# Output bias moved into the adapter stack, outputs copied out by ScalarE: two chained adapter layers on one core

## The chip, the cores and the metric

One NeuronCore of a Trainium2 chip runs the whole kernel. The metric is the device time of one execution in microseconds (us); the median over a few executions is compared.

## The reference

Eight sequences of 128 tokens (`B = 8`, `S = 128`, `D = 512`) go through two layers in float32. Each layer is a conditioned projection followed by a routed low-rank mixture, added to its input:

```python
# layer 0
c   = x @ W.T + bias + 0.5 * (x @ A[label]) @ Bl.T            # rank 32, 5 labels
e   = argmax(c @ route.T)                                     # 1 of 8 experts
x   = x + top_logit * ((c @ A_e.T) @ B_e.T)                   # rank 16
# layer 1
c   = x @ W + (x @ A[label]) @ B[label]                       # rank 16, 16 adapters
p   = softmax(c @ router.T); keep the best 2 of 8, renormalised
out = x + c @ W_base.T + b_base + 2.0 * sum_e p_e * ((c @ A_e.T) @ B_e.T)
```

`b_base`, 512 values added to every output row, is what the change is about.

## The kernel before

**Composition.** Layer 1's two projections are multiplied together ahead of the tokens. `m1` (512 x 648) holds, for each input feature, 128 expert-A columns, 8 router columns (together `SIDE = 136`) and 512 output columns; its diagonal carries the residual. The low-rank correction of each sequence is composed in the same way: `g1` = B[label] times the same right-hand side. Products in float32 are split into a high and a low part (`PASSES`: high*high, high*low, low*high), so each product is three matmuls.

**The correction stack.** For sequence b, `g1_stack[:, b, :]` has 128 partitions, 16 ranks times `SLOTS = 8` slots. Slots 0, 1 and 2 of each rank hold the rows of the three passes, slots 3 to 7 hold zeros. The token side `u1` has the same order (128 tokens, 16 ranks, 8 slots). `u1` is turned by TensorE (`turn_u1`), copied by ScalarE to `u1_t`, and multiplied with the stack by `adapt_side1` (columns 0 to 392: the scores and half of the outputs) and `adapt_base1` (the other 256).

**Pairs.** After the preparation, sequences run in four pairs p = 0 to 3, sides 0 and 1, sequence t = 2p + side. The stages of layer 1 of pair p are interleaved by hand with those of layer 0 of pair q = p + 1. Each engine's program is one fixed list. TensorE's, from the middle of a pair on, is

```python
adapt_side1(p, 0); base1(p, 0, early); adapt0(q, 0); adapt0(q, 1); side1(p, 1)
turn_gated1(p, 0); base1(p, 0, late); turn_u1(p, 1); turn_gated0(q, 0); turn_gated0(q, 1)
adapt_base1(p, 0); ffn1(p, 0); adapt_side1(p, 1); base1(p, 1, early); ffn0(q); base1(p, 1, late)
```

The products of one sequence gather in two PSUM banks, `acc[t % 2]`, and for the last sequence, t = 7, in `layer0`. So `side1(p, 1)` of pairs 1 and 2 may write only once the outputs of sequence t - 2 have left the same banks: `pe.wait_ge(y_ready, t - 1)` (line 458).

**Outputs.** `sum_y` on VectorE (lines 834 to 848) adds the accumulator and `b_base_all`, a copy of the bias on all 128 partitions, into `y`. In pairs 1 and 2, `sum_y(p - 1, 1)` stands just ahead of `route1(p, 0)`, the top-2 routing. `exp1` on ScalarE (line 660) takes the second result of `route1`. The last sequence leaves in two halves. SP's queue stores each output as its semaphore rises (line 265).

**Loads.** All DMAs are issued on SP, in program order: layer 0 weights, labels, the first two of four `cat1_w1` chunks with x of pair 0 between them, then reads of the labels into registers, gathers, the other chunks, the rest of `cat1_w1` (line 237), `exp_b`, and so on. The broadcast of `b_base` to 128 partitions is at line 246.

Of the kernel before, what the change touches and what calls it, by code (L numbers as in the profile page):

```python
# [12 lines left out]
P = 128  # L13
# [5 lines left out]
def adaln_ffn_kernel(nc, x_turned, labels, w0_cat0, lora_a0, exp_b, cat1_w1, lora1, b_base, out):  # L19
# [30 lines left out]
    SCALE_FFN1 = 32.0 / 16  # L50

    SLOTS = P // R1
    U1 = len(PASSES)


    NW = NCAT + D
# [4 lines left out]
    with ExitStack() as ctx:  # L61
# [11 lines left out]
        w0_cat0_n = sb("w0_cat0_n", [P, KC, D + SIDE + U0])  # L73
        exp_b_n = sb("exp_b_n", [ER, 2, D])
        cat1_w1_n = sb("cat1_w1_n", [P, KC, NW])
        b_base_all = sb("b_base_all", [P, D])
        labels_n = sb("labels_n", [1, 2, B], I32)
        lora_a0_g = sb("lora_a0_g", [P, B, KC, R0])
        lora1_g = sb("lora1_g", [P, B, 2, KC, R1])
# [63 lines left out]
        def base_part(t):  # L143
# [10 lines left out]
        a0_gathered = [sem(f"a0_gathered_{p}") for p in range(PAIRS)]  # L154
        const_step, m0_copied, a0_placed, a1_high, a1_placed, zeroed = (
            sem(n) for n in ("const_step", "m0_copied", "a0_placed", "a1_high", "a1_placed", "zeroed"))
        g1_stacked = [sem(f"g1_stacked_{n}") for n in range(len(BLOCKS))]
        cat1_w1_high, cat1_w1_low, lora_b1_high, lora_b1_low, exp_b0_high, exp_b0_low, exp_b1_high, exp_b1_low = (
            sem(n) for n in ("cat1_w1_high", "cat1_w1_low", "lora_b1_high", "lora_b1_low", "exp_b0_high", "exp_b0_low",
# [7 lines left out]
                             "x1_high", "x1_low"))  # L167
        side_scored, u1_high, u1_low, u1t_filled, u1t_copied, l1_ready = (
            sem(n) for n in ("side_scored", "u1_high", "u1_low", "u1t_filled", "u1t_copied", "l1_ready"))
        below_ready, expo_ready, gated1_ready, gated1t_filled, gated1t_high, gated1t_low, y_filled, y_ready, dve_step = (  # L170
            sem(n) for n in ("below_ready", "expo_ready", "gated1_ready", "gated1t_filled", "gated1t_high", "gated1t_low",
                             "y_filled", "y_ready", "dve_step"))

# [26 lines left out]
        @block.sync  # L202
        def _(sp):
            def load_x(q):

                if q >= 2:
                    sp.wait_ge(x1_summed, 2 * (q - 1))
                sp.dma_start(x_t[q % 2][:, :, :, :], x_turned[q]).then_inc(x_loaded[q % 2], 16)

            def load_cat1_w1(k):  # L210
                sp.dma_start(cat1_w1_n[:, k, 0:NFIRST], cat1_w1[:, k, 0:NFIRST]).then_inc(cat1_w1_in[k], 16)

            for k in range(KC):
                sp.dma_start(w0_cat0_n[:, k, :], w0_cat0[:, k, :]).then_inc(w0_cat0_in[k], 16)
                if k == 0:
                    sp.dma_start(labels_n[0:1, :, :], labels.rearrange("(a l) b -> a l b", a=1)).then_inc(labels_in, 16)
            load_cat1_w1(0)
            load_x(0)
            load_cat1_w1(1)


            sp.wait_ge(labels_in, 16)
            _, named0 = nc.values_load_multi_w_load_instructions(
                labels_n[0:1, 0, :], engines=(mybir.EngineType.SP,), min_val=0, max_val=L0 - 1)
            _, named1 = nc.values_load_multi_w_load_instructions(
                labels_n[0:1, 1, :], engines=(mybir.EngineType.SP,), min_val=0, max_val=L1 - 1)

            def gather_a0(b):
                sp.dma_start(lora_a0_g[:, b:b + 1, :, :],
                             lora_a0[bass.ds(named0[b], 1)].rearrange("a p c r -> p a c r")  # L230
                             ).then_inc(a0_gathered[b // 2], 16)

            gather_a0(0)
            gather_a0(1)
            for k in range(2, KC):
                load_cat1_w1(k)
            sp.dma_start(cat1_w1_n[:, :, NFIRST:NW], cat1_w1[:, :, NFIRST:NW]).then_inc(w1_rest_in, 16)
            sp.dma_start(exp_b_n[:, :, :], exp_b).then_inc(exp_b_in, 16)
            for b in range(B):
                sp.dma_start(lora1_g[:, b:b + 1, :, :, :],  # L240
                             lora1[bass.ds(named1[b], 1)].rearrange("a p m c r -> p a m c r")
                             ).then_inc(lora1_gathered, 16)
            load_x(1)
            for b in range(2, B):
                gather_a0(b)
            sp.dma_start(b_base_all[:, :], b_base.rearrange("(a n) -> a n", a=1).to_broadcast([P, D])).then_inc(b_base_in, 16)

            load_x(2)


            sp.wait_ge(zeroed, Z_G1_STACK)
            for k, (a, b) in enumerate(BLOCKS):
                sp.wait_ge(*low_of(F_G1 + k))
                for n, (_, part) in enumerate(PASSES):
                    sp.dma_start(g1_stack[n:P:SLOTS, :, a:b].bitcast(F32), g1[part][:, a:b].bitcast(F32)
                                 ).then_inc(g1_stacked[k], 16)
            for p in range(PAIRS):
                if p + 3 < PAIRS:
                    load_x(p + 3)
                for side in range(2):  # L260
                    t = 2 * p + side

                    for a, b in ((0, HB), (HB, D)) if t == B - 1 else ((0, D),):
                        sp.wait_ge(y_ready, t + 1 + a // HB)
                        sp.dma_start(out[t, :, a:b], y[:, y_slot(t), a:b]).then_inc(stored[side], 16)
            sp.wait_ge(stored[0], 16 * PAIRS)
            sp.wait_ge(stored[1], 16 * (PAIRS + 1))
# [3 lines left out]
        def _(pool):  # L271
# [13 lines left out]
            pool.wait_ge(zeroed, Z_U0)  # L285
            pool.memset(u0[:, :, R0:U0], 1.0).then_inc(const_step, 1)
            pool.memset(u1[:, :, :, :].bitcast(F32), 0.0).then_inc(zeroed, 1)
            pool.memset(g1_stack[:, :, :].bitcast(F32), 0.0).then_inc(zeroed, 1)

            def place_a0(t, side):  # L290
# [55 lines left out]
        def _(pe):  # L346
# [174 lines left out]
            score0(0, 1)  # L521
            multiply_first_w1(1)
            pe.wait_ge(const_step, 6)
            turn_u0(0, 0)
            turn_u0(0, 1)
            multiply_first_w1(2)
# [23 lines left out]
            for p in range(PAIRS - 1):  # L550
# [9 lines left out]
                else:  # L560

                    pe.wait_ge(*low_of(F_M1[3][1]))
                    side1(p, 1, early)
                    pe.wait_ge(g1_stacked[0], 16 * len(PASSES))
                turn_u0(q, 0)
                turn_u0(q, 1)
                adapt_side1(p, 0)
# [48 lines left out]
        def _(act):  # L616
# [31 lines left out]
            def high_u1(p, side):  # L648
                act.wait_ge(side_scored, 2 * p + side + 1)
                at = U1_AT[side]  # L650
                copy(u1[:, side, :, 0:U1 - 1], acc_of(2 * p + side)[:, at:at + R1].unsqueeze(2).to_broadcast([P, R1, U1 - 1])
                     ).then_inc(u1_high, 1)

            def copy_u1t(p, side):
                act.wait_ge(u1t_filled, 2 * p + side + 1)
# [6 lines left out]
            def high_gated1(p, side):  # L662
                act.wait_ge(gated1t_filled, 2 * p + side + 1)
                copy(gated1_t[HIGH][:, side, :], bank_gated1[:, side * P:(side + 1) * P]).then_inc(gated1t_high, 1)

            def high_first(k):
                act.wait_ge(cat1_w1_in[k], 16)
                copy(cat1_w1_s[HIGH][:, k, 0:NFIRST], cat1_w1_n[:, k, 0:NFIRST]).then_inc(cat1_w1_high, 1)

            high_first(0)  # L670
            filled(F_M0)
            copy(m0[0][:, 0:KC - 1, 0:SIDE], blocks(F_M0, KC - 1, SIDE)).then_inc(prep_high, 1)
            filled(F_M0_G0)
# [33 lines left out]
            for p in range(PAIRS - 1):  # L707
# [7 lines left out]
                copy_u0t(q, 0)  # L715
                copy_u0t(q, 1)
                exp1(p, 0)
                high_u1(p, 1)
                high_gated1(p, 0)
                copy_u1t(p, 1)  # L720
                high_gated0(q, 0)
                high_gated0(q, 1)
                high_x1(q, 0)
                high_x1(q, 1)
                exp1(p, 1)
# [2 lines left out]
            high_gated1(p - 1, 1)  # L728
            copy_u1t(p, 0)
            exp1(p, 0)  # L730
            high_u1(p, 1)
            copy_u1t(p, 1)
            high_gated1(p, 0)
            exp1(p, 1)
            high_gated1(p, 1)


        @block.vector
        def _(dve):
# [61 lines left out]
            def low_u1(p, side):  # L801
                dve.wait_ge(u1_high, 2 * p + side + 1)
                at = U1_AT[side]
                low(u1[:, side, :, U1 - 1], acc_of(2 * p + side)[:, at:at + R1], u1[:, side, :, 0]).then_inc(u1_low, 1)

            def route1(p, side):
                t = 2 * p + side
# [23 lines left out]
                low(gated1_t[LOW][:, side, :], bank_gated1[:, side * P:(side + 1) * P], gated1_t[HIGH][:, side, :]  # L831
                    ).then_inc(gated1t_low, 1)

            def sum_y(p, side):
                t = 2 * p + side
                if t == B - 1:

                    for h in range(2):
                        dve.wait_ge(y_filled, t + 1 + h)
                        dve.tensor_tensor(y[:, y_slot(t), h * HB:(h + 1) * HB], base_part(t)[:, h, :],  # L840
                                          b_base_all[:, h * HB:(h + 1) * HB], ALU.add).then_inc(y_ready, 1)
                    return
                dve.wait_ge(y_filled, t + 1)
                if p > 0:

                    dve.wait_ge(stored[side], 16 * p)
                dve.tensor_tensor(y[:, side, :].rearrange("p (a b) -> p a b", a=2), base_part(t),  # L847
                                  b_base_all[:, :].rearrange("p (a b) -> p a b", a=2), ALU.add).then_inc(y_ready, 1)

            low_w1(0, 0, 0, NFIRST)  # L850
            dve.wait_ge(*high_of(F_M0_G0))
            dve.tensor_copy(m0[1][:, :, 0:SIDE], m0[0][:, :, 0:SIDE]).then_inc(m0_copied, 1)
            for k in range(1, KC):
# [26 lines left out]
                                     ).then_inc(exp_b1_low, 1)  # L880
            sum_m1(3, 0)
            sum_m1(3, 1)
            dve.wait_ge(b_base_in, 16)
            for p in range(PAIRS - 1):
                q = p + 1
                low_u1(p, 0)
                if p > 0:
                    low_gated1(p - 1, 1)
                    sum_y(p - 1, 1)
                route1(p, 0)  # L890
                route0(q, 0)
                route0(q, 1)
# [1 line left out]
                low_gated1(p, 0)  # L894
                low_gated0(q, 0)
                low_gated0(q, 1)
                sum_y(p, 0)
                sum_x1(q, 0)
                sum_x1(q, 1)
                low_x1(q, 0)  # L900
# [6 lines left out]
            low_u1(p, 1)  # L907
            low_gated1(p, 0)
            route1(p, 1)
            sum_y(p - 1, 1)  # L910
            low_gated1(p, 1)
            sum_y(p, 0)
            sum_y(p, 1)


# [57 lines left out]
```

## Time and profile before

| | |
|---|---|
| time, median of 3 | 97.14 us (97.13 to 97.64) |
| the profiled execution's own time | 97.27 us |
| its span in the profile | 95.2 us |
| TensorE matmul busy | 86.7 us (91%) |
| VectorE busy | 53.5 us (56%) |
| ScalarE busy | 29.9 us (31%) |
| GpSimd busy | 23.1 us (24%) |
| TensorE clock granted | full from the first slice on, but for the end |

The profile counts from the start of the span; some 2.1 us of the execution's time lie outside it. Busy shares are averages over the preparation (to about 37 us), the pairs (to about 80 us) and the tail. PE is TensorE's matmul, PEld its weight load, DVE VectorE, ACT ScalarE, POOL GpSimd, SPq the DMA-issuing SP queue. The profile drops numbers from buffer names and shortens some: `u` is `u0` or `u1`, `gated` is `gated0` or `gated1`, `cat_w_n` is `cat1_w1_n`, `layer` is the PSUM tensor `layer0`. Most operations are recorded by a helper, so a line such as L356 or L621 covers many places of the program; the tile and the time tell them apart.

### The profile page before, as it was taken

To read this page: it belongs to the slowest core of one execution; us is meant where nothing else is said; L and a number is where in the kernel's file an instruction comes from. 1 tells how busy PE (TensorE), PEld (TensorE's weight loads), DVE (VectorE), ACT (ScalarE), POOL (GpSimd) and SP (SyncE) were. 2 spreads that over 40 slices of the span, in tenths; PEclk is the share of its full clock that TensorE was granted. 3 is DMA by queue.
4 is the path that set the end of the run, shared out by engine and by line. 5 is a ranking of instruction groups with operands and counts; after the bars stand their busy time and mean duration, and the time that the engine had idled before them with its cause. 6 is when DMAs were issued, how large, how long until landed. Compare 5 with 4: busy or idle time off the path is not lost.

```text
span 95.2 us, 1667 instructions
## 1 busy us (share of the span) xinstructions
PE 86.7 (91%) x576; PEld 83.4 (88%) x576; DVE 53.5 (56%) x187; ACT 29.9 (31%) x86; POOL 23.1 (24%) x47
## 2 busy tenths in 40 slices
PE   0399999999999999998999999999999999998950
PEld 0399999999989999996899999999999999997830
DVE  0000438448679643118659648659648689653880
ACT  5001454472547512332205230405230305222110
POOL 7992020029656822704000100400010200000000
PEclk9999999999999999999999999999999999999996
DMA  2989599996400639600001803020002002000036
GB/s 32 303 302 413 199 264 359 359 304 169 103 0 0 220 95 222 109 0 3 0 0 34 292 8 111 6 77 33 0 0 110 7 34 76 0 0 3 0 116 214
DMA packets 7018, 10.90 MB, mean 114 GB/s; under 512 B 738, under 2 KB 4322, under 8 KB 7010
## 3 DMA queue, kind: packets, MB, share of 16 engines
q1 hardware_dynamic: 7010, 10.80, 36.7%
q8 instruction: 4, 0.07, 0.3%
q14 instruction: 4, 0.03, 0.1%
HBM read 7.70 MB, written 2.10 MB: 103 GB/s over the span
## 4 chain that ended last, share of the span: by engine, by line
PE 75%; DVE 13%; DMA 3%; ACT 3%; issue 1%; DVEq 0%
PE acc L356 42%; PE layer L424 10%; PE layer L388 6%; PE layer L356 3%; DMA w_cat_n<-in_w_cat_dram 3%; PE bank_x_u L356 2%; PE bank_gated L388 2%; PE bank_x_u L348 2%; PE layer L348 2%; PE layer L434 1%; DVE m_f L769 1%; PE acc L488 1%; DVE gated L780 1%; DVE lora_b_s L744 1%; DVE gated L823 1%
## 5 line engine op out<-in xcount | busy, mean ns | idle before, releaser
L356 PE MATMUL acc<-m_b,x_t 128*128 128x408 f32 x84 | 18.0, 357 | 0.0
L356 PE MATMUL acc<-cat_w_s 128*128 128x392 f32 (+1 forms) x96 | 15.6, 315 | 0.0
L356 PEld LDWEIGHTS acc<-m_b,x_t 128*128 128x128 f32 x84 | 15.0, 188 | 0.3 <-issue 0.2
L356 PEld LDWEIGHTS acc<-cat_w_s 128*128 128x128 f32 x96 | 14.7, 189 | 0.2 <-issue 0.2
L744 DVE TENSOR_TENSOR cat_w_s<-cat_w_n,cat_w_s 128x904 fp32r<-128x904 f32 (+1 forms) x5 | 5.6, 1125 | 13.5 <-ACT cat_w_s L621 13.5
L356 PE MATMUL acc<-m_a,x_t 128*128 128x256 f32 x84 | 12.2, 285 | 0.0
L356 PEld LDWEIGHTS acc<-m_a,x_t 128*128 128x128 f32 x84 | 11.2, 190 | 0.1
L424 PE MATMUL layer<-m,x_t 128*128 128x168 f32 x64 | 10.3, 306 | 0.0
L388 PE MATMUL layer<-w_cat_n 128*128 128x136 f32 x24 | 6.5, 422 | 3.9 <-DMA w_cat_n<-in_w_cat_dram 3.9
L304 POOL CAST m_b<-lora_g 128x64 fp32r<-128x64 f32 x8 | 2.4, 294 | 31.1 <-PE acc L356 31.1
L388 PEld LDWEIGHTS layer<-w_cat_n 128*128 128x128 f32 x24 | 6.0, 329 | 3.9 <-DMA w_cat_n<-in_w_cat_dram 3.9
L424 PEld LDWEIGHTS layer<-m,x_t 128*128 128x128 f32 x64 | 9.3, 189 | 0.0
L621 ACT ACTIVATE x_t<-x_f 128x512 fp32r<-128x512 f32 x8 | 5.0, 632 | 7.9 <-DVE x_f L792 7.6
L621 ACT ACTIVATE cat_w_s<-cat_w_n 128x904 fp32r<-128x904 f32 (+1 forms) x5 | 4.9, 976 | 7.7 <-DMA cat_w_n<-in_cat_w_dram 7.7
L847 DVE TENSOR_TENSOR y<-acc,b_base_all 128x512 f32<-128x512 f32 x7 | 4.8, 688 | 3.0 <-PE acc L356 2.7
L356 PE MATMUL acc<-exp_b_s,gated_t 128*128 128x256 f32 x42 | 6.4, 287 | 0.0
L310 POOL TENSOR_TENSOR m_b<-m_f,m_b 128x392 fp32r<-128x392 f32 x4 | 4.1, 1036 | 6.8 <-ACT m_b L621 6.8
L744 DVE TENSOR_TENSOR x_t<-x_f,x_t 128x512 fp32r<-128x512 f32 x8 | 5.7, 726 | 0.1
L356 PEld LDWEIGHTS acc<-exp_b_s,gated_t 128*128 128x128 f32 x42 | 5.5, 189 | 0.0
L769 DVE TENSOR_TENSOR m_f<-acc,diag 128x392 f32<-128x392 f32 (+1 forms) x8 | 3.8, 487 | 2.9 <-PE acc L356 2.9
L621 ACT ACTIVATE u<-acc 128x32 fp32r<-128x32 f32 x7 | 1.4, 201 | 10.5 <-PE acc L356 10.5
L621 ACT ACTIVATE m_b<-m_f 128x392 fp32r<-128x392 f32 x4 | 2.1, 533 | 7.4 <-DVE m_f L769 7.4
(97 smaller groups left out, 136.8 us busy)
## 6 DMA issues: line engine op xcount, KB each, us to landing
x_t<-in_x_turned_dram SPq DMA_DIRECT2D x4, 512.0 KB, 4.6
cat_w_n<-in_cat_w_dram SPq DMA_DIRECT2D x4, 452.0 KB, 5.3
out_dram<-y SPq DMA_DIRECT2D x7, 256.0 KB, 2.0
w_cat_n<-in_w_cat_dram SPq DMA_DIRECT2D x4, 340.5 KB, 4.2
g_stack<-g SPq DMA_DIRECT2D x3, 196.0 KB, 3.3
lora_a_g<-in_lora_a_dram SPq DMA_DIRECT2D x8, 64.0 KB, 2.6
cat_w_n<-in_cat_w_dram SPq DMA_DIRECT2D x1, 512.0 KB, 7.0
exp_b_n<-in_exp_b_dram SPq DMA_DIRECT2D x1, 512.0 KB, 7.6
```

The costliest lines, as they stand in the source:

```text
L304: pool.tensor_copy(m1_b[HIGH][:, :, at:at + R1], src).then_inc(a1_high, 1)
L310: return pool.tensor_tensor(dst, exact, high.bitcast(F32), ALU.subtract)
L348: return pe.matmul(dst, src, ident[:, :], start=start, stop=True, is_transpose=True, skip_group_check=True)
L356: last = pe.matmul(dst, left[a], right[b], start=start and n == 0, stop=stop and n == 2, skip_group_check=True)
L388: last = pe.matmul(bank[:, at:at + SIDE], w0_cat0_n[:, k, c:D:KC], side0, start=k == 0 and at == 0, stop=k == KC - 1, skip_group_check=True)
L424: last = pe.matmul(bank_l0[side][:, 0:N0], x_t[q % 2][:, c, side, :], m0[side][:, c, :], start=c == 0, stop=c == KC - 1, skip_group_check= ...
L434: pe.matmul(bank_l0[side][:, 0:SIDE], u0_t[:, side, :], g0[:, :], start=False, stop=True, skip_group_check=True).then_inc(l0_ready, 1)
L488: pe.matmul(acc_of(2 * p + side)[:, at:at + NB], u1_t[:, side, :], g1_stack[:, 2 * p + side, 0:NB], start=False, stop=False, skip_group_ch ...
L621: return act.activation(dst, src, ACT.Copy, **more)
L744: return dve.tensor_tensor(dst, exact, high.bitcast(F32), ALU.subtract)
L769: dve.tensor_tensor(m1_f[:, c % 2, a:b], banks[BANK_OF[F_M1[c][n]]][:, 0:b - a], diag[:, at + a:at + b], ALU.add).then_inc(prep_low, 1)
L847: dve.tensor_tensor(y[:, side, :].rearrange("p (a b) -> p a b", a=2), base_part(t), b_base_all[:, :].rearrange("p (a b) -> p a b", a=2), A ...
```

## The change

The bias becomes two more rows of the correction stack, in slots that held zeros. The three passes move to slots 1, 2 and 5; slots 0 and 4 of rank 0 hold the high and the low part of `b_base` on the output columns, and the token side is 1.0 there. The same `adapt_side1` and `adapt_base1` matmuls then add the bias. `b_base` is loaded as one row, near the head of SP's list, and split by ScalarE and VectorE on one partition; two DMAs spread the two parts over the eight sequences of the stack. The outputs leave by plain copies on ScalarE, but for the second half of the last sequence, which VectorE copies. `sum_y` and the broadcast load go.

```diff
-    U1 = len(PASSES)
+    PASS_SLOT = (1, 2, 5)
+    BIAS_SLOT = (0, 4)
...
-        b_base_all = sb("b_base_all", [P, D])
+        b_base_n = sb("b_base_n", [1, D])
+        b_base_s = [sb(f"b_base_s{h}", [1, D], F32R) for h in range(2)]
...
             load_cat1_w1(0)
             load_x(0)
+            sp.dma_start(b_base_n[:, :], b_base.rearrange("(a n) -> a n", a=1)).then_inc(b_base_in, 16)
             load_cat1_w1(1)
...
-            sp.dma_start(b_base_all[:, :], b_base.rearrange("(a n) -> a n", a=1).to_broadcast([P, D])).then_inc(b_base_in, 16)
-
             load_x(2)
             sp.wait_ge(zeroed, Z_G1_STACK)
+            for h, ready in enumerate((b_base_high, b_base_low)):
+                sp.wait_ge(ready, 1)
+                sp.dma_start(g1_stack[BIAS_SLOT[h]:BIAS_SLOT[h] + 1, :, SIDE:NCAT].bitcast(F32),
+                             b_base_s[h][:, :].bitcast(F32).unsqueeze(1).to_broadcast([1, B, D])
+                             ).then_inc(bias_stacked, 16)
...
-                        sp.wait_ge(y_ready, t + 1 + a // HB)
+                        if a == 0:
+                            sp.wait_ge(y_ready, t + 1)
+                        else:
+                            sp.wait_ge(last_y_ready, 1)
...
             pool.memset(u1[:, :, :, :].bitcast(F32), 0.0).then_inc(zeroed, 1)
+            pool.wait_ge(zeroed, Z_U1)
+            for at in BIAS_SLOT:
+                pool.memset(u1[:, :, 0:1, at:at + 1].bitcast(F32), 1.0).then_inc(ones_set, 1)
             pool.memset(g1_stack[:, :, :].bitcast(F32), 0.0).then_inc(zeroed, 1)
...
+            def copy_y(p, side):                       # ScalarE
+                t = 2 * p + side
+                if t == B - 1:
+                    act.wait_ge(y_filled, t + 1)
+                    copy(y[:, y_slot(t), 0:HB], base_part(t)[:, 0, :]).then_inc(y_ready, 1)
+                    return
+                act.wait_ge(y_filled, t + 1)
+                if p > 0:
+                    act.wait_ge(stored[side], 16 * p)
+                copy(y[:, side, :].rearrange("p (a b) -> p a b", a=2), base_part(t)).then_inc(y_ready, 1)
...
             high_first(0)
+            act.wait_ge(b_base_in, 16)
+            copy(b_base_s[HIGH][:, :], b_base_n[:, :]).then_inc(b_base_high, 1)
             filled(F_M0)
...
                 exp1(p, 0)
+                if p > 0:
+                    copy_y(p - 1, 1)
                 high_u1(p, 1)
...
                 high_gated0(q, 1)
+                copy_y(p, 0)
                 high_x1(q, 0)
...
             exp1(p, 0)
+            copy_y(p - 1, 1)
             high_u1(p, 1)
...
             high_gated1(p, 1)
+            copy_y(p, 0)
+            copy_y(p, 1)
...
+            def copy_last_y():                         # VectorE
+                t = B - 1
+                dve.wait_ge(y_filled, t + 2)
+                dve.tensor_copy(y[:, y_slot(t), HB:D], base_part(t)[:, 1, :]).then_inc(last_y_ready, 1)
...
             low_w1(0, 0, 0, NFIRST)
+            dve.wait_ge(b_base_high, 1)
+            low(b_base_s[LOW][:, :], b_base_n[:, :], b_base_s[HIGH][:, :]).then_inc(b_base_low, 1)
...
                 if p > 0:
                     low_gated1(p - 1, 1)
-                    sum_y(p - 1, 1)
                 route1(p, 0)
...
-                sum_y(p, 0)
                 sum_x1(q, 0)
...
             route1(p, 1)
-            sum_y(p - 1, 1)
             low_gated1(p, 1)
-            sum_y(p, 0)
-            sum_y(p, 1)
+            copy_last_y()
```

TensorE also waits for the ones ahead of `turn_u0(0, 0)` and for `bias_stacked` ahead of the first `adapt_side1`.

## Rows read from the trace of the kernel before

**Rows 1.** The page: span, and busy time of TensorE.
```profile
span 95.2 us, 1667 instructions
...
PE 86.7 (91%) x576; PEld 83.4 (88%) x576; DVE 53.5 (56%) x187; ACT 29.9 (31%) x86; POOL 23.1 (24%) x47
```

**Rows 2.** ScalarE's groups by shape: busy us, mean ns, idle before.
```profile
L621 ACT ACTIVATE x_t<-x_f 128x512 fp32r<-128x512 f32 x8 | 5.0, 632 | 7.9 <-DVE x_f L792 7.6
...
L621 ACT ACTIVATE g<-acc 128x392 fp32r<-128x392 f32 x1 | 0.5, 480 | 0.0
L621 ACT ACTIVATE g<-acc 128x256 fp32r<-128x256 f32 x1 | 0.4, 378 | 0.0
```

**Rows 3.** Timeline of pair 1 around `adapt_side1(1, 0)`: start us, us, what.
```profile
56.19 0.43 PE L488 MATMUL acc<-g_stack,u_t 128*128 128x392 f32 x1
56.25 0.69 DVE L847 TENSOR_TENSOR y<-acc,b_base_all 128x512 f32<-128x512 f32 x1 [1.36 <-PE acc L356]
...
56.86 0.16 DVE L811 MAX8 top<-acc 128x8 f32<-128x8 f32 x1
...
57.31 0.21 ACT L660 ACTIVATE expo<-below 128x8 f32<-128x8 f32 x1 [0.51 <-DVE below L812]
...
57.52 2.16 PEld L356 LDWEIGHTS acc<-m_b,x_t 128*128 128x128 f32 x12
```

**Rows 4.** The chain that ended last: start us, us, what.
```profile
42.30 0.02 issue
...
75.39 0.27 PE bank_x_u L348
```

**Rows 5.** Timeline of pair 0: two copies on ScalarE, back to back.
```profile
46.80 0.44 ACT L621 ACTIVATE gated_t<-layer 128x128 fp32r<-128x128 f32 x2
```

**Rows 6.** Timeline of pair 1: the weight load of `turn_u1(1, 1)`.
```profile
60.78 0.14 PEld L348 LDWEIGHTS bank_x_u<-ident,u 128*128 128x128 f32 x1 [0.15 <-DVE u L744]
```

**Rows 7.** Timeline of the tail.
```profile
90.70 0.28 ACT L621 ACTIVATE gated_t<-bank_gated 128x128 fp32r<-128x128 f32 x1 [1.65 <-PE bank_gated L348]
...
91.03 1.06 PE L356 MATMUL layer<-exp_b_s,gated_t 128*128 128x256 f32 x6 [0.37 <-ACT gated_t L621]
91.22 0.68 DVE L847 TENSOR_TENSOR y<-acc,b_base_all 128x512 f32<-128x512 f32 x1
91.82 0.74 DVE L840 TENSOR_TENSOR y<-layer,b_base_all 128x256 f32<-128x256 f32 x2
```

**Rows 8.** Timeline of SP in the tail: the last three stores, and the last alone.
```profile
91.93 1.30 SPq L265 DMA_DIRECT2D out_dram<-y  x3
...
92.78 0.45 SPq L265 DMA_DIRECT2D out_dram<-y  x1
```

**Rows 9.** Windows of 0.2 us: length, busy by engine, PEclk, DMA share, GB/s.
```profile
92.60:92.80 0.20, 0.00 (x0) 0.00 (x0) 0.00 (x0) 0.00 (x0) 0.00 (x0) 1.00 0.19 72
...
94.20:94.40 0.20, 0.00 (x0) 0.00 (x0) 0.00 (x0) 0.00 (x0) 0.00 (x0) 0.50 0.24 72
```

**Rows 10.** Timeline of the head: issues, ScalarE and GpSimd.
```profile
3.39 0.43 SPq L208 DMA_DIRECT2D x_t<-in_x_turned_dram  x1
...
11.24 0.51 ACT L621 ACTIVATE m<-layer 128x408 f32<-128x408 f32 x1 [1.05 <-PE layer L388]
...
11.80 0.70 SPq L237 DMA_DIRECT2D cat_w_n<-in_cat_w_dram  x1
...
12.97 0.52 POOL L292 COPY m<-lora_a_g 128x128 f32<-128x128 f32 x2 [5.17 <-DMA lora_a_g<-in_lora_a_dram]
...
19.23 1.06 ACT L621 ACTIVATE cat_w_s<-cat_w_n 128x1024 fp32r<-128x1024 f32 x1
```

**Rows 11.** Issue to landing: the four loads of x, then line 237's load.
```profile
DMA to landing us min/median/max: 3.3/4.6/7.1
...
DMA to landing us min/median/max: 7.0/7.0/7.0
```

**Rows 12.** SP's own waits: in total, times, longest.
```profile
SPq L253 <- DVE g L744: 3.1, 1, 3.1
```

More of the change, by code:

```diff
@@ L156, in adaln_ffn_kernel @@
             sem(n) for n in ("const_step", "m0_copied", "a0_placed", "a1_high", "a1_placed", "zeroed"))
+        b_base_high, b_base_low, bias_stacked, ones_set = (
+            sem(n) for n in ("b_base_high", "b_base_low", "bias_stacked", "ones_set"))
         g1_stacked = [sem(f"g1_stacked_{n}") for n in range(len(BLOCKS))]
@@ L169, in adaln_ffn_kernel @@
             sem(n) for n in ("side_scored", "u1_high", "u1_low", "u1t_filled", "u1t_copied", "l1_ready"))
-        below_ready, expo_ready, gated1_ready, gated1t_filled, gated1t_high, gated1t_low, y_filled, y_ready, dve_step = (
+        below_ready, expo_ready, gated1_ready, gated1t_filled, gated1t_high, gated1t_low, y_filled, y_ready, last_y_ready, dve_step = (
             sem(n) for n in ("below_ready", "expo_ready", "gated1_ready", "gated1t_filled", "gated1t_high", "gated1t_low",
-                             "y_filled", "y_ready", "dve_step"))
+                             "y_filled", "y_ready", "last_y_ready", "dve_step"))
         F_M0, F_M0_G0 = 0, 1
@@ L254, in _ @@
                 for n, (_, part) in enumerate(PASSES):
-                    sp.dma_start(g1_stack[n:P:SLOTS, :, a:b].bitcast(F32), g1[part][:, a:b].bitcast(F32)
+                    sp.dma_start(g1_stack[PASS_SLOT[n]:P:SLOTS, :, a:b].bitcast(F32), g1[part][:, a:b].bitcast(F32)
                                  ).then_inc(g1_stacked[k], 16)
@@ L523, in _ @@
             pe.wait_ge(const_step, 6)
+            pe.wait_ge(ones_set, len(BIAS_SLOT))
             turn_u0(0, 0)
@@ L564, in _ @@
                     pe.wait_ge(g1_stacked[0], 16 * len(PASSES))
+                    pe.wait_ge(bias_stacked, 16 * len(BIAS_SLOT))
                 turn_u0(q, 0)
@@ L650, in high_u1 @@
                 at = U1_AT[side]
-                copy(u1[:, side, :, 0:U1 - 1], acc_of(2 * p + side)[:, at:at + R1].unsqueeze(2).to_broadcast([P, R1, U1 - 1])
-                     ).then_inc(u1_high, 1)
+                copy(u1[:, side, :, PASS_SLOT[0]:PASS_SLOT[1] + 1],
+                     acc_of(2 * p + side)[:, at:at + R1].unsqueeze(2).to_broadcast([P, R1, 2])).then_inc(u1_high, 1)
             def copy_u1t(p, side):
@@ L803, in low_u1 @@
                 at = U1_AT[side]
-                low(u1[:, side, :, U1 - 1], acc_of(2 * p + side)[:, at:at + R1], u1[:, side, :, 0]).then_inc(u1_low, 1)
+                low(u1[:, side, :, PASS_SLOT[2]], acc_of(2 * p + side)[:, at:at + R1], u1[:, side, :, PASS_SLOT[0]]).then_inc(u1_low, 1)
             def route1(p, side):
@@ L832, in low_gated1 @@
                     ).then_inc(gated1t_low, 1)
[L834 to L848, printed above, removed]
+            def copy_last_y():
+                t = B - 1
+                dve.wait_ge(y_filled, t + 2)
+                dve.tensor_copy(y[:, y_slot(t), HB:D], base_part(t)[:, 1, :]).then_inc(last_y_ready, 1)
             low_w1(0, 0, 0, NFIRST)
+            dve.wait_ge(b_base_high, 1)
+            low(b_base_s[LOW][:, :], b_base_n[:, :], b_base_s[HIGH][:, :]).then_inc(b_base_low, 1)
             dve.wait_ge(*high_of(F_M0_G0))
@@ L882, in _ @@
             sum_m1(3, 1)
-            dve.wait_ge(b_base_in, 16)
             for p in range(PAIRS - 1):
```

## The prediction

> **What bounds the kernel now.** The page comes first: TensorE's matmuls are busy for 86.7 of the 95.2 us [rows 1], and the order of its work is a fixed list. An engine with idle time can therefore gain nothing by itself. The change matters only where TensorE waits for somebody, where it would newly wait, and after its last matmul. So I read next the timelines of TensorE's neighbours in the pairs, to find how early each thing it waits for is ready, then the tail, and last the head, where the bias load moves. In rows 3 the reader is to see that `sum_y` (0.69 us on VectorE) sits between the adapting matmul and the routing, and that the accumulator which it frees is ready well before `side1(1, 1)` needs it at 57.52. In rows 6 TensorE waits a little for VectorE. In rows 7 to 9 the last stores queue one behind the other.
>
> **The matmuls do not change.** The bias rows take slots that held zeros, and the adapting matmuls keep their shape. TensorE's work costs 0 more or less.
>
> **VectorE loses its adds, pairs 1 and 2.** The adapting matmul of pair 1 starts at 56.19 and lasts 0.43, so it ends at 56.62; yet MAX8, the head of the routing, starts only at 56.86, as `sum_y` runs from 56.25 to 56.94 [rows 3]. In pair 0, where no add stands there, some 0.02 lies between the same matmul's end and MAX8 [rows 4]. Without the add MAX8 starts at about 56.65, and the routing and all VectorE does behind it move 0.21 earlier. Who waits for that: `turn_u1(1, 1)`, whose weight load stood idle 0.15 for VectorE's low part of u1 [rows 6]; pair 2 shows the same, a turn that takes 0.27 in the chain [rows 4]. With VectorE 0.21 ahead the wait goes, if u1's scores are not themselves late. Gain up to 0.15 a pair, 0.30 in all; they come back below.
>
> **The accumulator is freed later.** This is the part that speaks against the change. `copy_y(p - 1, 1)` stands on ScalarE behind `exp1(p, 0)`, and so behind the first two steps of the routing; `sum_y` stood before them. `side1(p, 1)` of pairs 1 and 2 waits for it, and behind `side1` is all the rest of TensorE's list. Step by step for pair 1:
> - MAX8 at 56.65 instead of 56.86. The exponential starts 57.31 - 56.86 = 0.45 behind MAX8 [rows 3], so at 57.10.
> - Two copies of ScalarE back to back take 0.44 [rows 5]; one of that shape takes 0.28 [rows 7], so they overlap by 0.12. The exponential lasts 0.21 [rows 3], so the copy can start at 57.10 + 0.21 - 0.12 = 57.19 to 57.20.
> - The copy of 128 x 512 from PSUM is not in the trace. From PSUM 256 columns took 378 ns and 392 took 480 [rows 2]: 0.75 ns a column, so 570 ns for 512, and a little for the two pieces of its source. Nearest above: 632 ns from SBUF [rows 2] and 690 ns for VectorE's add of the same shape [rows 3]. I take 0.59, between 0.57 and 0.69, as the PSUM rows are the nearest. It ends at 57.79.
> - From ScalarE's end to TensorE's start I take the 0.05 between 90.98 and 91.03 [rows 7]. `side1(1, 1)` starts at 57.84; it started at 57.52 [rows 3].
>
> So a new wait of 0.32 (0.30 to 0.42) in pair 1, and pair 2 repeats it. What is late next: u1's scores of this side come 0.32 later, at which time VectorE has nothing else to do, and the 0.15 of `turn_u1` is covered by work that itself came later. Net per pair 0.32 - 0.15 = 0.17, and for two pairs **+0.34** (bounds: +0.30 with the 0.57 copy, +0.54 with the 0.69 copy, +0.82 if each stop also lays bare a weight load of 0.14 as in rows 6; and -0.30 if `side1` turns out not to wait).
>
> Whether ScalarE is the right engine is seen from its rows: a copy scaled to 0.59 against 0.69 for the add on VectorE. [...]
>
> `copy_y(p, 0)` stands before `high_x1` on ScalarE. The work that hides it is `ffn0` and `base1`, during which ScalarE waited for VectorE's sum of x1 anyway; 0 cost, and up to 0.59 a pair if it were not so. In pair 3 the copy of t = 5 falls before ScalarE's next operand, also 0; `side1(3, 1)` has no such wait.
>
> **The tail.** Before, VectorE adds t = 6 from 91.22 to 91.90, then two halves to 91.82 + 0.74 = 92.56 [rows 7]. Stores are issued at 91.93 and two more up to 93.23, the last at 92.78 [rows 8]: it was ready at 92.56 and waited for the issue before it, 0.45 long. The DMA engines are nearly empty at 92.60 to 92.80 (share 0.19), then full, and only in 94.20 to 94.40 does the share fall to 0.24 [rows 9]: data of the last three stores, about 92.78 to 94.25. The first of them started 92.78 - 91.93 = 0.85 behind its issue, and the three need 94.25 - 92.78 = 1.47 for 512 KB, so 0.37 for the last 128 KB.
> After, ScalarE copies t = 6 directly behind the high part of the gates (90.70 + 0.28 [rows 7]), from 90.9 to 91.5, 0.4 earlier than VectorE did. The first half of t = 7 is there when three of the last six matmuls are done, about 91.75 (they end at 91.03 + 1.06 = 92.09 [rows 7]); its copy, 0.38 as 256 columns in rows 2, ends at 92.15, and its issue holds SP until 92.65. VectorE's half is ready at 92.09 + 0.41 = 92.5, less if a copy is shorter than the add, which gains nothing: SP is not free before 92.67. Its data then start at 92.67 + 0.85 = 93.52, the earlier ones being through, and end at 93.89 instead of 94.25. **-0.36** (bounds: -0.05, if the end hangs on the last copy alone; -0.50, if SP could issue the last store at 92.53, as soon as it is ready).
>
> **The head.** The bias load costs SP one issue, at most 0.43 as that of x, plus 0.04 [rows 10]. All that SP does behind it, label reads and gathers too, moves by 0.33 to 0.47. Which of this is covered: line 237's load is issued at 11.80 and lands 7.0 later, at 18.80 [rows 10, 11]; ScalarE takes it at 19.23, so 0.43 of cover and a loss of 0 to 0.04. Were that cover gone, each 0.1 would go through the split of this block, the first routing and VectorE's list to TensorE. GpSimd's first gather is used at 12.97, and TensorE's scores come 1.4 later. ScalarE now waits for the bias behind `high_first(0)`: x lands at 3.39 + 7.1 = 10.5 [rows 10, 11] and the bias row directly behind it; a one-partition copy of 512, priced as 0.63 [rows 2], ends at 11.15, before the operand at 11.24 for which ScalarE stood idle 1.05 [rows 10]. VectorE's 0.7 for the low part fits before its next operand, which comes from ScalarE 1.5 later. GpSimd's two tiny fills and one wait lie in 5.17 of idle time before 12.97 [rows 10]. The two bias writes are issued while SP waits 3.1 for g1 [rows 12] and are read only in pair 0. TensorE's two added waits find their semaphores long raised. The broadcast's own issue and transfer lay in time that nobody waited for. Sum **+0.02**; 0 to +0.3.
>
> **Sum.** +0.34 - 0.36 + 0.02 = 0.00 on the profiled execution's 97.27. That one lies 0.13 above the median of 97.14, and the runs spread from 97.13 to 97.64; between the two I say **97.2**. The rivals below are reckoned on the median. About 0.5% (0.49 us) is what a measurement of this kernel can tell from no change.
>
> **Rivals.**
> 1. The new wait does not arise: the copy on ScalarE ends before TensorE is really through with `adapt0`, whose matmuls still run when the next weight load is listed. For it: the matmul stream has some tenths queued. Against: a semaphore wait stands before that very weight load. Then -0.30 - 0.36 + 0.02, so 96.5, faster.
> 2. Slower, by the wait at `side1(p, 1)` alone: if the copy's two pieces cost as two copies of 256, 2 x 0.38 = 0.76 [rows 2], and each stop lays bare a weight load of 0.14, a pair costs 0.32 + 0.17 + 0.14 - 0.15 = 0.48; 0.96 - 0.36 + 0.02 = +0.62, 97.8. It decides from 0.25 later than I have it, that is from a start of `side1(1, 1)` at 58.09. For it: a source in two banks, which no row prices. Against: VectorE's add reads the same two pieces in 0.69 [rows 3], while two adds of 256 take 0.74 even with their overlap [rows 7].
> 3. The tail gives nothing, the end being set by the last issue and its receipt: +0.34 - 0.05 + 0.02, 97.5, still no change by the bound.
> 4. The edit does nothing in the pairs, as TensorE is the bound and all is covered: 0 there, -0.36 + 0.02 in all: 96.8, no change.
>
> **How the numbers follow.** The forecast as sized has 0.38, rival 3 0.10, rival 4 0.08: no change 0.56. Rival 1: faster 0.20. Rival 2, with a late head load in it: slower 0.24. The range reaches to rival 1, **96.5**, and takes in rival 2 and 0.1 of the head's bound, **97.9**; what lies outside is rival 1 with the longer tail gain, and rival 2 with the rest of the head's.
>
> **What would show it.** Right: MAX8 of pairs 1 and 2 directly behind the adapting matmul; TensorE idle some 0.3 before `side1` of side 1 in both, released by ScalarE's copy to y of about 0.59; no more wait in `turn_u1` there; the last store issued about 0.1 earlier relative to the last matmul, and its data not queued. Wrong: no idle time ahead of `side1`, a copy of 0.7 or more, a wait of ScalarE for the bias that delays the scores of layer 0, or line 237's block taken later than 19.3.

## The result, and the profile after

The changed kernel takes 97.45 us in the median of 22 runs (97.32 to 98.08); the kernel before, measured beside it in 22 runs, 97.17 us. The ratio is 1.003, with a 95% interval of 1.0016 to 1.0044: slower by some 0.28 us, less than the 0.5% (0.49 us) that the prediction takes as its bound. That bound was wider than it had to be: the interval reaches 0.14% to either side, so with 22 runs a difference of this size is told from none. The profiled executions differ by 97.44 - 97.27 = 0.17 us. All ratios here and below are of fast executions; one of the twelve of e1, of 468.2 us, counts as slow and is left out of its ratio, and why it was so slow is not known.

The page of the changed kernel, the lines that answer to [rows 1]:

```profile
span 95.4 us, 1672 instructions
...
PE 86.9 (91%) x576; PEld 83.5 (87%) x576; DVE 49.6 (52%) x180; ACT 34.3 (36%) x95; POOL 23.3 (24%) x49
```

VectorE is busy 3.9 us less and ScalarE 4.4 us more, and none of it has moved TensorE's 91%. The shares say nothing of what happened; the places do. The timeline of pair 1, answering to [rows 3] and, in its last line, to [rows 6]:

```profile
56.19 0.42 PE L502 MATMUL acc<-g_stack,u_t 128*128 128x392 f32 x1
...
56.65 0.17 DVE L847 MAX8 top<-acc 128x8 f32<-128x8 f32 x1 [1.76 <-PE acc L502]
...
57.12 0.21 ACT L676 ACTIVATE expo<-below 128x8 f32<-128x8 f32 x1 [0.31 <-DVE below L848]
...
57.23 0.58 ACT L637 ACTIVATE y<-acc 128x512 f32<-128x512 f32 x1
...
57.84 0.34 SPq L276 DMA_DIRECT2D out_dram<-y  x1
...
57.93 2.15 PEld L370 LDWEIGHTS acc<-m_b,x_t 128*128 128x128 f32 x12 [0.34 <-issue]
57.96 2.46 PE L370 MATMUL acc<-m_b,x_t 128*128 128x408 f32 x12 [0.16 <-ACT y L637]
...
60.98 0.14 PEld L362 LDWEIGHTS bank_x_u<-ident,u 128*128 128x128 f32 x1
```

The adapting matmul starts at 56.19, as before. MAX8 follows at 56.65 and no longer at 56.86. The copy stands behind the exponential and ends at 57.81. TensorE's first weight load of `side1(1, 1)`, at 57.52 before, starts at 57.93 after 0.34 of idle time, and the matmul behind it names ScalarE's copy as what it waited for. The turn of u1 at 60.98 has no idle time in brackets any more; before it had 0.15.

The tail of the same kernel, answering to [rows 7] and [rows 8]; the SP lines are the issues of the last two stores, each from a window around it:

```profile
91.37 0.59 ACT L637 ACTIVATE y<-acc 128x512 f32<-128x512 f32 x1
...
91.53 1.07 PE L370 MATMUL layer<-exp_b_s,gated_t 128*128 128x256 f32 x6 [0.37 <-ACT gated_t L637]
92.28 0.38 ACT L637 ACTIVATE y<-layer 128x256 f32<-128x256 f32 x1 [0.31 <-PE layer L370]
92.64 0.42 DVE L873 COPY y<-layer 128x256 f32<-128x256 f32 x1 [0.83 <-PE layer L370]
...
92.69 0.33 SPq L276 DMA_DIRECT2D out_dram<-y  x1
...
93.09 0.43 SPq L276 DMA_DIRECT2D out_dram<-y  x1
```

And windows of 0.2 us of it, columns as in [rows 9]:

```profile
93.80:94.00 0.20, 0.00 (x0) 0.00 (x0) 0.00 (x0) 0.00 (x0) 0.00 (x0) 1.00 0.76 246
94.00:94.20 0.20, 0.00 (x0) 0.00 (x0) 0.00 (x0) 0.00 (x0) 0.00 (x0) 1.00 0.74 256
...
94.40:94.60 0.20, 0.00 (x0) 0.00 (x0) 0.00 (x0) 0.00 (x0) 0.00 (x0) 1.00 0.23 72
```

Everything is to be read from the end of the last matmul, 92.60 here and 92.09 before. VectorE's half is ready at 93.06, 0.46 behind it (0.47 before). SP has been free since 93.02 and issues the half's store at 93.09, 0.49 behind the last matmul; before, the last issue stood 0.69 behind it (92.78). The data end at about 94.45, 1.85 behind the last matmul; before it was 2.16 [rows 7, 9]. Both ends are estimates from the share of the last window. The DMA share of 0.76 and 0.74 before the last store's data shows a gap: nothing queued ahead of them.

The head, ScalarE, answering to [rows 10]:

```profile
10.45 0.61 ACT L637 ACTIVATE b_base_s<-b_base_n 1x512 fp32r<-1x512 f32 x1
...
11.23 0.51 ACT L637 ACTIVATE m<-layer 128x408 f32<-128x408 f32 x1 [0.17 <-PE layer L402]
...
15.17 0.96 ACT L637 ACTIVATE cat_w_s<-cat_w_n 128x904 fp32r<-128x904 f32 x1 [1.13 <-DMA cat_w_n<-in_cat_w_dram]
...
19.23 1.06 ACT L637 ACTIVATE cat_w_s<-cat_w_n 128x1024 fp32r<-128x1024 f32 x1
```

The bias row's copy ends at 11.06, its cover shrinks from 1.05 to 0.17 of idle time, and line 237's block of before is taken at 19.23 again. One block between them does come later: ScalarE waits 1.13 for the load of the third chunk of `cat1_w1` and takes it at 15.17; before, it was 14.51. The fourth is taken at 17.09, as before (17.10), so that delay is covered.

For the experiments it helps to cut each trace at two adapting matmuls of side 0, as the chain that ended last places them: that of pair 1 and that of pair 3. The kernel before:

```profile
56.43 0.18 PE acc L488
...
84.27 0.20 PE acc L488
```

The changed kernel:

```profile
56.43 0.19 PE acc L502
...
84.72 0.19 PE acc L502
```

The chain has no overlaps: it starts a matmul where the one before it ends, so the first of them stands at 56.43 and not at 56.19. The stretch between holds both places where TensorE waits for an output in the changed kernel; the stretch from the second to the end of the span holds the tail. The span is given to a tenth, so the tail is good to some 0.05.

| kernel | pair 1 to pair 3, us | pair 3 to the end of the span, us |
|---|---|---|
| before | 84.27 - 56.43 = 27.84 | 95.2 - 84.27 = 10.93 |
| changed | 84.72 - 56.43 = 28.29 | 95.4 - 84.72 = 10.68 |

So +0.45 in the pairs and -0.25 in the tail. The start of pair 1 is at 56.43 in both: the head costs nothing in these two executions.

### The profile page after: what moved, and what is told of

The parts are those of the page before. It is cut to its first block, busy times and chain, and to the rows that moved or that the text cites. A ratio compares the mean times of both kernels' runs of the same rounds, so it can differ in the third digit from the quotient of the medians.

```text
span 95.4 us, 1672 instructions
## 1 busy us (share of the span) xinstructions
PE 86.9 (91%) x576; PEld 83.5 (87%) x576; DVE 49.6 (52%) x180; ACT 34.3 (36%) x95; POOL 23.3 (24%) x49
## 4 chain that ended last, share of the span: by engine, by line
PE 74%; DVE 14%; ACT 4%; DMA 3%; issue 2%
PE acc L370 41%; PE layer L438 10%; PE layer L402 6%; PE layer L370 5%; DMA w_cat_n<-in_w_cat_dram 3%; PE bank_x_u L370 2%; PE bank_gated L402 2%; PE layer L362 2%; DVE m_f L805 1%; PE bank_x_u L362 1%; PE acc L502 1%; DVE gated L816 1%; DVE below L848 1%; DVE lora_b_s L780 1%; ACT y L637 1%
## 5 line engine op out<-in xcount | busy, mean ns | idle before, releaser
L828 DVE TENSOR_TENSOR x_f<-bank_x_u,x_t 128x512 f32<-128x512 f32 x4 | 2.8, 688 | 4.4 <-PE bank_x_u L370 4.4
```

Of the source, the lines that this page charges most:

```text
L828: dve.tensor_tensor(x1_f[:, 2 * r:2 * r + 2, :, :], (bank_x1_u1[:, :], bank_l0[1])[r].rearrange("p (c s t) -> p c s t", c=2, s=2), x_t[q % ...
```

## The experiments

Theory: TensorE's two stops for the accumulator, behind ScalarE's copy, cost the time, and an earlier store of sequence 6 gives part of it back in the tail. Rivals: ScalarE's copies or the bias rows cost wherever they are; the copies are harmless and the tail did nothing.

**The copy ahead of the exponential, in pairs 1 and 2.** (`e1_copy_ahead`)

```diff
+                if p > 0:
+                    copy_y(p - 1, 1)
                 exp1(p, 0)
-                if p > 0:
-                    copy_y(p - 1, 1)
                 high_u1(p, 1)
```

> The changed kernel, with the copy of sequence 2p - 1 ahead of the exponential of pair p on ScalarE in pairs 1 and 2, not behind it. Theory (the two waits of side 1's first product for the accumulator cost the time): the copy runs from about 56.72 to 57.30 in pair 1, before TensorE asks at 57.5; both waits go, the 0.15 that VectorE's lead saved in each turn stays saved, so the adapting matmul of pair 3 starts about 0.3 earlier than in the kernel before (83.8 against 84.11), and with the shorter tail the time is 0.994 of before, 96.6. Rival A (the copies disturb TensorE wherever they stand on ScalarE, or the bias rows cost): stays at 1.002 to 1.004. Rival B (the saved turns were noise, only the waits count): 0.997.

96.93 us in the median, ratio 0.9963 (0.9944 to 0.9981). The timeline of its pair 1:

```profile
56.82 0.17 DVE L847 MAX8 top<-acc 128x8 f32<-128x8 f32 x1 [1.76 <-PE acc L502]
56.86 0.60 ACT L637 ACTIVATE y<-acc 128x512 f32<-128x512 f32 x1
...
57.33 0.22 ACT L676 ACTIVATE expo<-below 128x8 f32<-128x8 f32 x1
...
57.69 2.16 PEld L370 LDWEIGHTS acc<-m_b,x_t 128*128 128x128 f32 x12
...
60.76 0.14 PEld L362 LDWEIGHTS bank_x_u<-ident,u 128*128 128x128 f32 x1
```

The copy ends at 57.46, 0.23 ahead of the weight load, which now follows without idle time, and the turn at 60.76 doesn't wait either. Pair 1 to pair 3 takes 84.04 - 56.60 = 27.44 us: 0.85 less than in the changed kernel and 0.40 less than before. The exponential, now behind the copy, starts 0.51 behind MAX8 and no longer 0.47, and nobody waited for it. The same copies on the same engine thus gain where they stand early and lose where they stand late; rival A falls. The time is between the theory's 0.994 and rival B's 0.997; its interval holds the second and ends just above the first. That the turns count is shown by the stretch, not by the time.

**The bias part alone: all copies on VectorE, at the old places.** (`e2_vector_copies`; ScalarE's copies are taken out.)

```diff
+            def copy_y(p, side):                       # VectorE
+                t = 2 * p + side
...
+                dve.tensor_copy(y[:, side, :].rearrange("p (a b) -> p a b", a=2), base_part(t)).then_inc(y_ready, 1)
...
                     low_gated1(p - 1, 1)
+                    copy_y(p - 1, 1)
                 route1(p, 0)
...
                 low_gated0(q, 1)
+                copy_y(p, 0)
...
             route1(p, 1)
+            copy_y(p - 1, 1)
             low_gated1(p, 1)
+            copy_y(p, 0)
+            copy_y(p, 1)
             copy_last_y()
```

> The bias part alone: bias rows in the stack, one-row load, no broadcast; all outputs leave by copies on VectorE, at the places where the adds stood. Theory: head and stack cost nothing, a copy of 512 from PSUM on VectorE lasts as the add, 0.69, so 1.000 of before, with no wait at side 1's first product, the turns waiting 0.15 again, and the old tail. Rival A (load, split, bias writes or the ones cost time): above 1.002. Rival C (a copy reads one operand less and is much shorter than the add): 0.998 or less by the turns.

97.25 us, ratio 1.0014 (0.9996 to 1.0031), which leaves 1.000 and a cost of up to 0.3 us open. The trace is closer: 84.31 - 56.48 = 27.83 us in the pairs and 95.2 - 84.31 = 10.89 in the tail, both as before to 0.04. VectorE's copies of this kernel, then the waits for VectorE's part of `u` ahead of the turns, in this kernel and in the changed one:

```profile
L873 DVE COPY y<-acc 128x512 f32<-128x512 f32 x7 | 4.8, 688 | 3.0 <-PE acc L370 2.7
```

```profile
PEld bank_x_u L362 <- DVE u L774: 1.0, 3, 0.5
```

```profile
PEld bank_x_u L362 <- DVE u L780: 0.9, 2, 0.5
```

A plain copy from PSUM takes VectorE 688 ns, what the add took; dropping the second operand saves nothing, and rival C falls. The turns have three waits, as in the kernel before: those of pairs 0 and 3, which the changed kernel has too, and the 0.15 of pair 1, which it has lost.

**Pairs changed, tail as before.** (`e3_tail_on_vector`)

```diff
             exp1(p, 0)
-            copy_y(p - 1, 1)
             high_u1(p, 1)
...
             high_gated1(p, 1)
-            copy_y(p, 0)
-            copy_y(p, 1)
...
             route1(p, 1)                               # VectorE
+            copy_y(p - 1, 1)
             low_gated1(p, 1)
+            copy_y(p, 0)
+            copy_y(p, 1)
             copy_last_y()
```

> The changed kernel with the last three sequences copied by VectorE, at the old places; pairs as changed. Theory: the pairs' loss stays, 0.45 us by the start of the adapting matmul of pair 3 (84.56 against 84.11), the tail's gain goes: 1.0045 to 1.006 of before. Rival (the tail gave nothing): 1.003, as the changed kernel.

97.84 us, ratio 1.0071 (1.0052 to 1.009). The stretch in the pairs is 84.64 - 56.36 = 28.28, as in the changed kernel; the tail is 95.6 - 84.64 = 10.96, as before. The tail's part did give time. The ratio is above the 1.0045 to 1.006 that were expected, though its interval reaches down into them; the two stretches give only 0.44 + 0.03 = 0.47 over the kernel before, and where the rest of the median's excess lies is open.

**Pairs as before, tail changed.** (`e4_pairs_on_vector`)

```diff
                 exp1(p, 0)
-                if p > 0:
-                    copy_y(p - 1, 1)
                 high_u1(p, 1)
...
                 high_gated0(q, 1)
-                copy_y(p, 0)
...
                     low_gated1(p - 1, 1)               # VectorE
+                    copy_y(p - 1, 1)
                 route1(p, 0)
...
                 low_gated0(q, 1)
+                copy_y(p, 0)
```

> The changed kernel with the first five sequences copied by VectorE, at the old places; tail as changed. Theory: no loss in the pairs (adapting matmul of pair 3 within 0.05 of 84.11), the tail's gain of 0.2 to 0.3 us stays: 0.997 to 0.998 of before. Rival A (ScalarE's copies in the pairs are harmless, the loss is elsewhere): 1.002 to 1.003.

96.84 us, ratio 0.9967 (0.9955 to 0.9979). The pairs take 84.19 - 56.36 = 27.83 us and the tail 94.8 - 84.19 = 10.61. The two halves of the change are separate: one loses 0.44, the other gains 0.3, by the traces.

**The copy that frees the accumulator doubled.** (`e5_copy_twice`; the extra copy goes to a spare tile, all outputs are still computed.)

```diff
+                if twice:
+                    copy(spare[:, p, :].rearrange("p (a b) -> p a b", a=2), base_part(t))
                 copy(y[:, side, :].rearrange("p (a b) -> p a b", a=2), base_part(t)).then_inc(y_ready, 1)
...
                 if p > 0:
-                    copy_y(p - 1, 1)
+                    copy_y(p - 1, 1, twice=True)
```

> The changed kernel, with a second copy of the same accumulator, into a spare tile, ahead of the one that frees it, in pairs 1 and 2. Theory (the free accumulator is the only thing that TensorE waits for there): side 1's first product starts later by one back-to-back copy, 0.49, in both pairs, 58.45 against 57.96 in pair 1; +0.98 on the changed kernel, 1.013 of before. Rival (the stop has another cause and the copies are covered): 1.003.

98.35 us, ratio 1.0116 (1.0092 to 1.0141). The timeline of its pair 1:

```profile
57.28 0.58 ACT L638 ACTIVATE spare<-acc 128x512 f32<-128x512 f32 x1
...
57.76 0.59 ACT L638 ACTIVATE y<-acc 128x512 f32<-128x512 f32 x1
...
58.46 0.67 PEld L371 LDWEIGHTS acc<-m_b,x_t 128*128 128x128 f32 x4 [0.83 <-issue]
```

The second copy ends at 58.35 and TensorE goes on at 58.46. The pairs take 85.75 - 56.48 = 29.27 us, 0.98 more than in the changed kernel, as expected to the hundredth. The second copy starts 0.48 behind the first (57.28 to 57.76), and 0.49 a pair is what it adds, so it is the end of this copy that TensorE waits for.

**Sequence 6 back on VectorE, on top of e1.** (`e6_t6_on_vector`)

```diff
             high_gated1(p, 1)
-            copy_y(p, 0)
+            act.wait_ge(y_ready, B - 1)
             copy_y(p, 1)
...
             low_gated1(p, 1)                           # VectorE
+            copy_y6()
             copy_last_y()
```

> The kernel with the copy ahead of the exponential (e1_copy_ahead), with sequence 6 copied by VectorE again, behind the low part of the gates, ScalarE's first half of sequence 7 behind it. Theory (the tail gains because sequence 6 leaves some 0.4 earlier, so that the last halves' data don't queue): data of the last three stores run without a gap again, the span grows by 0.2 to 0.3 over e1: 0.9985 to 0.9995 of before. Rival (the gain comes from sequence 5, stored early, or from the two engines' halves): 0.996, as e1.

96.80 us, ratio 0.9967 (0.9952 to 0.9983): by the time alone the rival would stand, and e1 and this kernel can't be told apart. The trace tells their tails apart. This execution reached pair 1 0.30 earlier than e1's (56.30 against 56.60), before anything that the edit touches. From pair 3 on it takes 94.7 - 83.75 = 10.95 us, where e1 takes 94.7 - 84.04 = 10.66 and the kernel before 10.93. Its windows:

```profile
92.20:92.40 0.20, 0.00 (x0) 0.00 (x0) 0.00 (x0) 0.00 (x0) 0.00 (x0) 1.00 0.57 215
92.40:92.60 0.20, 0.00 (x0) 0.00 (x0) 0.00 (x0) 0.00 (x0) 0.00 (x0) 1.00 0.98 358
92.60:92.80 0.20, 0.00 (x0) 0.00 (x0) 0.00 (x0) 0.00 (x0) 0.00 (x0) 1.00 0.99 369
92.80:93.00 0.20, 0.00 (x0) 0.00 (x0) 0.00 (x0) 0.00 (x0) 0.00 (x0) 1.00 1.02 384
93.00:93.20 0.20, 0.00 (x0) 0.00 (x0) 0.00 (x0) 0.00 (x0) 0.00 (x0) 1.00 0.96 312
93.20:93.40 0.20, 0.00 (x0) 0.00 (x0) 0.00 (x0) 0.00 (x0) 0.00 (x0) 1.00 1.02 338
93.40:93.60 0.20, 0.00 (x0) 0.00 (x0) 0.00 (x0) 0.00 (x0) 0.00 (x0) 1.00 1.06 348
93.60:93.80 0.20, 0.00 (x0) 0.00 (x0) 0.00 (x0) 0.00 (x0) 0.00 (x0) 1.00 0.86 287
```

From 92.3 to 93.8 the DMA engines never pause: the three last stores queue again, as before. Sequence 5 is stored early in this kernel, and the last sequence is split between the two engines; these two alone give nothing in the tail. The ten traces agree: the stretch from pair 3 takes 10.89 to 10.96 us where VectorE copies sequence 6 (before, e2, e3, e6) and 10.61 to 10.69 where ScalarE does. The times of e1 and e6 do not bear it out: their ratios differ by 0.0004, some 0.04 us, where a tail longer by 0.29 should make 0.003. What makes up for it is open; one execution of each was traced.

**Sequence 6 earlier still, on top of e1.** (`e7_t6_early`)

```diff
             exp1(p, 1)
+            copy_y(p, 0)
             high_gated1(p, 1)
-            copy_y(p, 0)
             copy_y(p, 1)
```

> e1_copy_ahead with sequence 6 copied ahead of the last high part of the gates on ScalarE, some 1.5 us earlier. Theory: in e1 the last half's data already start some 0.85 behind their issue, after a gap, so only the copy of the last half sets the end: no more than 0.05 gained, 0.996. Rival (the store of sequence 6 still holds the last ones back): 0.994 or less.

96.69 us, ratio 0.9946 (0.9925 to 0.9966): nearer to the rival's 0.994 than to the theory's 0.996, and the interval holds both. The trace speaks for the theory: its tail takes 94.7 - 84.07 = 10.63 us against e1's 10.66, so no more was had there, as e1's last data already had the DMA engines to themselves. One line of its windows, between the data of the two halves:

```profile
93.20:93.40 0.20, 0.00 (x0) 0.00 (x0) 0.00 (x0) 0.00 (x0) 0.00 (x0) 1.00 0.51 159
```

Its interval overlaps those of e1, e4 and e6; a difference from them is not shown. Its median is the lowest of all versions, and it is faster than both kernels of this study.

**The wait covered by TensorE's own work.** (`e8_base_first`)

```diff
+                if p > 0:
+                    base1(p, 0, late)
                 side1(p, 1, range(KC) if p > 0 else range(KC - 1, KC))
                 turn_gated1(p, 0)
-                base1(p, 0, late if p > 0 else range(KC))
+                if p == 0:
+                    base1(p, 0, range(KC))
                 turn_u1(p, 1)
```

> The changed kernel with TensorE's order changed in pairs 1 and 2: the second half of base1(p, 0), 0.71 of matmuls, ahead of side1(p, 1), so that it covers the wait for the accumulator. Theory: the wait of about 0.4 at side 1's first product goes, but the turn of u1 has lost its cover: scores, ScalarE's high part, VectorE's low part take 0.5 to 0.6 behind side 1, less 0.1 for the other turn, so some 0.4 to 0.5 is waited for there: 1.003 to 1.006 of before, nothing won. Rival (the order is free): 0.996 to 0.997.

97.75 us, ratio 1.0056 (1.0038 to 1.0075). Its pair 1:

```profile
58.48 2.16 PEld L370 LDWEIGHTS acc<-m_b,x_t 128*128 128x128 f32 x12
...
61.49 0.14 PEld L362 LDWEIGHTS bank_x_u<-ident,u 128*128 128x128 f32 x1 [0.71 <-DVE u L783]
```

`side1` no longer waits, and the turn of u1 stands idle for 0.71 instead, where 0.4 to 0.5 was expected. The pairs take 85.41 - 56.69 = 28.72 us, 0.43 more than in the changed kernel. Against e1, which has neither stop, that is 1.28 / 2 = 0.64 a pair, and the changed kernel's 0.85 / 2 = 0.43: the stop was moved and became half as long again.

## Why the prediction was right

The forecast was "no change by the bound", 97.2 us in 96.5 to 97.9; measured were 97.45 and +0.3%. It was right as a balance of a loss and a gain, and both were a little worse than forecast: a loss of 0.45 in the pairs for 0.34, a gain of 0.25 in the tail for 0.36.

- **The accumulator freed later.** The mechanism is shown by e1, e4 and e5: TensorE waits for ScalarE's copy. Its steps: MAX8 at 56.65 (forecast 56.65), exponential at 57.12 (57.10), copy from 57.23 to 57.81 (57.20 to 57.79), TensorE's next weight load at 57.93 (57.84). The term that was too small is the last one: from the copy's end to TensorE's start I took the 0.05 of [rows 7], and it was 0.12, and 0.11 in e5. SP saw the same copy after 0.03. The stop costs 0.41 at the weight load, not 0.32, and 0.85 / 2 = 0.43 a pair by the stretches of the changed kernel and e1.
- **The turn of u1.** The wait went, and saved more than forecast: e1, in which no stop for the accumulator is left, takes 0.40 less in the pairs than the kernel before, 0.20 a pair, where 0.15 was forecast for each turn. So the two pairs cost 0.85 - 0.40 = 0.45 and not 0.64 - 0.30 = 0.34. In pair 2 of the kernel before no idle time stands ahead of that weight load; the prediction took it from the turn's 0.27 in the chain [rows 4], which is 0.11 in the changed kernel.
- **The copy's length.** 578 to 601 ns in the changed kernel, within the 0.57 to 0.69 of the forecast. The slower rival, two pieces at 0.76, falls with it. From the Trainium skill (ScalarE: Activation LUTs, What ACT_TABLE_LOAD costs), 186 ns and 0.833 ns an element for an ACTIVATE with immediate scale and bias, comes an estimate of 613 ns for 512 elements; the trace has it a little shorter. The rule of the Trainium skill that gives simple arithmetic to VectorE (ScalarE: Activation LUTs, Rules for kernel authors) names `relu`, `max`, `min`, `add` and `mul` and puts VectorE's lead down for bf16, so it does not decide this float32 copy; here VectorE takes 688 ns for it.
- **The tail.** That the new places of the copies give time there is shown by e3 and e4, in the times too. The mechanism, sequence 6 out of the way of the last halves, is shown by the traces, e6's against e1's above all, not by the times of those two. The data end 0.31 earlier relative to the last matmul (forecast 0.36); counted from pair 3 the span gains 0.25. That the forecast came so close is in part luck, as two of its steps were wrong and nearly cancel. I had SP hold the last store until 92.67, 0.58 behind the last matmul, by an issue of 0.45; the first half's issue took 0.33, the last one starts 0.49 behind, and VectorE's copy, ready 0.04 after SP is free, decides. And I had its data end 0.85 + 0.37 = 1.22 behind the issue; it was 94.45 - 93.09 = 1.36.
- **The head.** 0 (forecast 0.02), by the start of pair 1 at 56.43 in both traces; over all the traces that start lies anywhere from 56.30 to 56.69, so less than some tenths can't be seen there.
- **Rivals.** Rival 1 (no wait) and rival 4 (nothing in the pairs) fall by the idle time in the pairs; rival 3 (the tail gives nothing) names the measured time almost exactly, by chance, and falls by e3 and e4. The sum by the traces is +0.45 - 0.25 = +0.20 on the span, against 0.00 forecast; the medians give +0.28.

## What to carry to other kernels

An operation that frees a buffer for which another engine will wait belongs as early in its engine's list as its operand allows. Here a copy 0.1 shorter than the add it replaced lost 0.45 us in the pairs because it stood behind one small exponential; the same copy placed ahead of it made that a gain of 0.40, the time that VectorE's lighter list saves in the turns. Where two engines share a list of moves, read for each buffer who asks for it first, and when: busy shares had nothing to say on either sign. When an edit has a loss and a gain of tenths in places that don't overlap, cut the trace between them and compare the stretches; the times alone could not separate e1 from e6.

## What the runs showed of the hardware that was not expected

- From ScalarE's end to TensorE's next weight load it took 0.12 us ahead of `side1(1, 1)` (0.11 in e5), but 0.05 in the tail (91.48 to 91.53); SP was released by the same copy in 0.03. What makes the difference was not tried.
- VectorE's copy of 512 columns from PSUM takes as long as its add of a second operand from SBUF, 688 ns each in the mean (e2 and before); ScalarE's copy takes 590 (changed kernel).
- In seven kernels VectorE's reciprocal of the last routing starts about 0.1 behind its operand (0.10 in the changed kernel, 90.05 + 0.08 to 90.23), in before, e2 and e4 0.03 to 0.04. Those three have VectorE's output work in the pairs. The cause is open; it is worth some 0.05 us of the tail.
